# Writing a filter's zeros on two engines at the start, and moving chunk rows in two transfers

## The edit

The first half of `toep` is zeroed by GpSimd at the start of its stream, before its first wait for data. The second half is zeroed by ScalarE as its first operation, a copy of a constant with scale 0. SP waits for either under its own semaphore. In each chunk the rows and the results go in two transfers of 64 partitions x 2 x 256 values, where there were four of 64 x 256.

```diff
             for b in range(B):
                 ...
                 if b < 2:
-                    sp.wait_ge(s["toep_zero"], b + 1)
+                    sp.wait_ge(s["toep_zero_late" if b else "toep_zero"], 1)
                     load(2 * b)
                     load(2 * b + 1)
...
             def rows_in(n):
                 ...
                 for bb in range(2):
-                    for j in range(2):
-                        sp.dma_start(x_in[HH[bb], j, :], x4[2 * j + bb, n]).then_inc(s["x_in"], 16)
+                    sp.dma_start(x_in[HH[bb]], x4[bb::2, n].rearrange("j t c -> t j c")).then_inc(s["x_in"], 16)
             def rows_out(n):
                 sp.wait_ge(s["y_out"], n + 1)
                 for bb in range(2):
-                    for j in range(2):
-                        sp.dma_start(out4[2 * j + bb, n], y_out[HH[bb], j, :]).then_inc(s["stored"], 16)
+                    sp.dma_start(out4[bb::2, n].rearrange("j t c -> t j c"), y_out[HH[bb]]).then_inc(s["stored"], 16)
...
         def _(pool):
             ...
+            pool.memset(toep[:, 0:2], 0.0).then_inc(s["toep_zero"], 1)
             pool.wait_ge(s["half_set"], 3)
             ...
             for b in range(B):
                 for h in range(2):
                     a_power(b, h)
-                if b < 2:
-                    pool.memset(toep[:, 2 * b:2 * b + 2], 0.0).then_inc(s["toep_zero"], 1)
...
         def _(act):
+            act.wait_ge(s["half_set"], 3)
+            late = arena[:, A_V + A_T // 2:A_V + A_T]
+            act.activation(late, powers[:, 0, 0:1].broadcast_to((P, A_T // 2)), ACT.Copy, scale=0.0).then_inc(s["toep_zero_late"], 1)
             act.wait_ge(s["small_in"], 16)
```

More of the change, by code:

```diff
@@ L213, in build @@
             "g_step", "g_exp",
-            "toep_zero", *(f"toep{i}_in" for i in range(NB)), "fir_mm", "fir_prod", "fir_add", "fir_sum", "fir_turn", "fir_out", "fgate_mm", "fgate",
+            "toep_zero", "toep_zero_late", *(f"toep{i}_in" for i in range(NB)), "fir_mm", "fir_prod", "fir_add", "fir_sum", "fir_turn", "fir_out", "fgate_mm", "fgate",
             "beta_mm", "beta_T", "beta_out", "beta_in",
@@ L505, in _ @@
                 tail_step(n)
-            sp.wait_ge(s["stored"], 64 * N)
+            sp.wait_ge(s["stored"], 32 * N)
         @block.gpsimd
@@ L628, in output @@
                 pool.wait_ge(s["t3"], n + 1)
-                pool.wait_ge(s["stored"], 64 * n)
+                pool.wait_ge(s["stored"], 32 * n)
                 pool.tensor_tensor(y_out, t3, x1[:, n % 2], ALU.add).then_inc(s["y_out"], 1)
@@ L1343, in residual @@
                 dve.wait_ge(s["t1"], n * 1 + 1)
-                dve.wait_ge(s["x_in"], n * 64 + 64)
+                dve.wait_ge(s["x_in"], n * 32 + 32)
                 dve.wait_ge(s["y_out"], max(n - 1, 0))
```

## What the kernel has to compute

```python
def attn(h):                                   # h = layernorm(x)
    q, k, v = (silu(short_conv(h @ W.T, c)) for W, c in ((Wq, conv_q), (Wk, conv_k), (Wv, conv_v)))
    beta = sigmoid(h @ Wb.T)
    delta = delta_rule_chunkwise(q, k, v, beta)      # a scan over chunks with a carried state
    s, m, l = fir(v, fir_s), fir(v, fir_m), fir(v, fir_l)      # 3, 15 and 63 taps, per channel
    p = softmax((einsum(h, gate_w) + gate_b) / exp(log_temp))  # five gates, then mixed with eps
    o = p0 * s + p1 * m + p2 * l + p3 * delta + p4 * v
    return rmsnorm(o, norm_w) @ Wo.T

def ffn(h):                                    # h = layernorm(x); prev = h of the row before
    xr, xk = mu_r * h + (1 - mu_r) * prev, mu_k * h + (1 - mu_k) * prev
    return sigmoid(xr @ W_r) * (relu(xk @ W_k) ** 2 @ W_v)

x = x + layernorm(attn(layernorm(x)))
x = x + layernorm(ffn(layernorm(x)))
```

## Where the time went without the edit

| what | value |
|---|---|
| median of 3 runs | 650.09 us (649.5 to 651.35) |
| the profiled execution's own time | 647.69 us |
| its span | 645.9 us |
| TensorE busy | 558.2 us (86%) |
| VectorE busy | 483.4 us (75%) |
| GpSimd busy | 302.6 us (47%) |
| ScalarE busy | 282.3 us (44%) |
| mean granted TensorE clock | 0.95 of full speed |
| `arena<-x`, rows of the chunks | 64 transfers of 64 KB, median 2.4 us to landing |
| `out<-arena`, results | 64 transfers of 64 KB |

### Its profile

One profiled execution on the slowest core, in us unless ns is written; L12 is line 12 of the kernel. 1 busy time (PEld: TensorE's weight loads), 2 busy tenths in 40 slices (PEclk: granted clock), 3 DMA queues, 4 the chain that ended last, 5 costly groups with the idle time before them and its releaser, 6 DMA issues.

```text
span 645.9 us, 26569 instructions
## 1 busy us (share of the span) xinstructions
PE 558.2 (86%) x11052; PEld 450.6 (70%) x11052; DVE 483.4 (75%) x1198; ACT 282.3 (44%) x719; POOL 302.6 (47%) x377
## 2 busy tenths in 40 slices
PE   3678857999898979899999999999978999999963
PEld 2566645666676768777877878778767888888742
DVE  6899784655796835775969799797866888888763
ACT  2588881111465632453525445363433344433321
POOL 4411003777303700773606279361568856665332
PEclk9799998999999877797989999999989999999988
DMA  9369335797045154323323242332232133222101
GB/s 286 100 160 254 124 115 147 167 221 163 18 81 101 37 106 90 60 50 85 58 50 60 55 80 52 84 62 48 56 69 51 54 70 66 61 50 53 35 18 33
DMA packets 122951, 57.05 MB, mean 88 GB/s; under 512 B 92240, under 2 KB 114640, under 8 KB 122832
## 3 DMA queue, kind: packets, MB, share of 16 engines
q1 hardware_dynamic: 122832, 55.35, 37.6%
HBM read 36.36 MB, written 18.95 MB: 86 GB/s over the span
## 4 chain that ended last, share of the span: by engine, by line
PE 33%; DVE 22%; issue 19%; POOL 15%; SPq 4%; DMA 4%; ACT 2%; POOLq 0%; DVEq 0%; ACTq 0%
PE bank L1847 7%; PE bank L1618 6%; DVE cva L1106 5%; POOL arena L616 4%; PE bank L1697 3%; POOL arena L563 3%; POOL seq L607 3%; POOL seq L605 3%; PE bank L1840 3%; PE bank L1872 2%; DVE arena L1224 2%; DVE arena L1312 2%; DVE arena L1319 2%; DVE seq L1094 2%; PE bank L1532 2%
## 5 line engine op out<-in xcount | busy, mean ns | idle before, releaser
L616 POOL TENSOR_TENSOR arena<-arena,neg_half 128x2 f32<-128x2 f32 (+1 forms) x64 | 62.5, 977 | 177.1 <-DVE arena L1307 102.5
L1224 DVE SCALAR_TENSOR_TENSOR arena<-bank,small,arena 128x256 f32<-128x256 f32 x192 | 91.2, 482 | 18.4 <-ACT arena L854 13.7
L1198 DVE TENSOR_TENSOR seq<-bank,seq 128x384 f32<-128x384 f32 x64 | 35.2, 557 | 28.9 <-PE bank L1618 17.3
L1618 PE MATMUL bank<-arena 128*64 128x192 f32 x512 | 50.1, 338 | 5.0 <-DVE seq L1198 3.1
L535 POOL TENSOR_TENSOR seq<-seq 128x256 f32<-128x256 f32 x32 | 23.3, 728 | 53.4 <-DVE seq L1198 53.3
L563 POOL TENSOR_TENSOR arena<-seq,powers 128x16 f32<-128x16 f32 x16 | 47.5, 2970 | 0.0
L854 ACT ACTIVATE arena<-bank,small 128x256 f32<-128x256 f32 x64 | 29.9, 469 | 37.0 <-PE bank L1697 37.0
L1106 DVE SCALAR_TENSOR_TENSOR cva<-bank,small,cva 128x256 f32<-128x256 f32 x96 | 40.0, 477 | 7.7 <-ACT cva L732 7.4
L1618 PEld LDWEIGHTS bank<-arena 128*64 128x64 f32 x512 | 35.0, 139 | 14.3 <-issue 7.9
L1697 PE MATMUL bank<-arena,w_k 128*128 128x268 f32 x128 | 38.9, 442 | 3.3 <-DMA arena<-xnT_scratch 3.2
L1369 DVE SCALAR_TENSOR_TENSOR seq<-seq,small,arena 128x256 f32<-128x256 f32 x64 | 38.0, 646 | 0.3
(11 more groups left out here) (168 smaller groups left out, 1439.8 us busy)
## 6 DMA issues: line engine op xcount, KB each, us to landing
arena<-fl SPq DMA_DIRECT2D x32, 192.0 KB, 6.7
arena<-fms SPq DMA_DIRECT2D x32, 192.0 KB, 7.1
arena<-xnT_scratch SPq DMA_DIRECT2D x32, 134.0 KB, 2.7
gram_scratch<-arena SPq DMA_DIRECT2D x32, 128.0 KB, 2.4
arena<-v_scratch SPq DMA_DIRECT2D x32, 128.0 KB, 3.1
arena<-x SPq DMA_DIRECT2D x64, 64.0 KB, 2.4
out<-arena SPq DMA_DIRECT2D x64, 64.0 KB
xnT_scratch<-seq SPq DMA_DIRECT2D x2, 1027.0 KB, 6.6
```

The source lines that it names most:

```text
L616: pool.tensor_tensor(dst, src, half8 if k == U else neg_half[:, 0:k], ALU.pow).then_inc(s[dst_sem], 1)
L1198: nc.vector.tensor_tensor(fprod[:, q % (2 * FPAIRS), :], bank[fir_bank(q)][:, 0:2 * ROW], fgate[:, q // (TILES // 2), :], ALU.mult).then_i ...
L1224: nc.vector.scalar_tensor_tensor(cv[:, t], ps[:, :, j:j + C], conv_w[:, 1 - t // 2, t % 2, j:j + 1], cv[:, t], ALU.mult, ALU.add).then_inc ...
L1618: last = mm(out_[HH[i], hh], vwin[:, P * pr + 64 * hh + d, :], toep[:, g % NB, :, :, cin, :], start=True, stop=True)
```

## A guess before measuring

VectorE was taken to set the opening's pace, compute engines the chunks'. Gains of 2.4 + 2.1 + 0.9 = 5.4 us took 650.1 to 644.7, with a small allowance to 645.0 us, range 641.8 to 648.3.

## Timing with the edit

Faster: a run takes 1.4% less time than it did.

The kernel takes 640.22 us (median of 3 runs, 638.33 to 640.38) where it took 650.09: a ratio of 0.9861, 95% interval 0.9813 to 0.9909. The medians differ by 9.9 us; the ratio stands for a gain of 9.0, its interval for 5.9 to 12.2. A ratio here leaves out executions more than 1.5% above the fastest of their kernel, so it can differ from the quotient of the medians. The profiled execution took 640.38 us with a span of 638.6, so the two traces differ by 7.3 us and hold most, not all, of the gain.

The account below looks back on a forecast made before the run.

Parts of the forecast that it names:

- The stall: Opening, VectorE: normalising L1094 stands still during GpSimd's first memset (5.31 us); eight take 7.65 us, about 2.3 without it.
- The term for the first memset: Opening: without the stall under GpSimd's first memset, the convolution at L1106 can start some 2.4 us sooner.
- The term for the second memset: Second sequence's L1094 on VectorE: six operations took 3.82 us, 1.75 without the stall, so 2.1 us is lost.
- The early zeros: Opening: GpSimd's half from about 1 to 6.3 us, ScalarE's half, 5 us, during a transfer wait; nothing counted.
- the allowance for a stall of the statistics: Opening: early memset overlaps VectorE's first statistics, which might stall 1.5 us; forecast raised from 644.7 to 645.0 us.
- The end: After the last result: two fewer issues save 1.2 us, less 0.3 for a transfer of double size: 0.9 us.
- a store of double size: End of the kernel: a transfer of double size gives back an estimated 0.3 us of the 1.2 saved.
- The transfers brought nothing elsewhere: In the chunks: four fewer issues on the transfer queue bring no gain, since compute engines set the pace there.
- The way to the other side: Projections moved into TensorE's slower opening give back 4.5 us, larger transfers land later: 650.5 us; within 0.3% 0.12, slower 0.05.

## Afterwards

### Why the prediction was right and where it fell short

The prediction was 645.0 us with a range of 641.8 to 648.3; 640.22 was measured, below the range. The direction and the mechanism held, the size did not. **The main cause of the gain is that VectorE's normalising no longer stands still under GpSimd's memsets of 5.2 us, and that TensorE, no longer starved, keeps its clock.** In the traces this brings GpSimd's first operation for the third sequence, a mark of the opening's pace, from 39.42 to 33.20 us, and with the zeros moved alone the kernel took 640.16 us, ratio 0.9867 (0.9824 to 0.991). With the transfers merged alone the ratio was 1.0 (0.9957 to 1.0042).

- *The stall.* The prediction read it rightly: eight normalising operations took 7.65 us before and 2.83 after, where it reckoned 2.3. It is the memset and no late semaphore: made to begin only when GpSimd's operation for which the normalising waits (the power) was complete, it stretched the eight to 7.80 us again. The Trainium skill, "SBUF — State Buffer", section "Who interferes with whom", says that VectorE's `tensor_scalar` can take the port pair that it shares with GpSimd, and that whichever operation holds the pair blocks the other. The trace agrees: the `tensor_scalar` stalls, and the convolution (2.05 us for five) does not.

- *The term for the first memset, 2.4 us, is the step that failed.* It counted how much sooner the convolution could start and put TensorE's clock at nothing: the projection behind it kept its old length. What the stall also did was to leave TensorE idle for 3.99 us, after which the second projection ran at a granted clock of 0.50 (1.2 GHz) and took 3.79 us. After the change TensorE waits 1.24 us and the projection takes 1.99. Up to the second sequence's normalising (26.81 us before, 22.27 after) the first memset was thus worth 4.5 us: 2.7 from the convolution, 1.8 from the clock. That the idle time was the reason is shown by a run that filled it with unneeded matmuls and left the stall: the projection took 1.99 us. The Trainium skill, "TensorE: Matmul & The Clock Gate", section "HAM oscillation — how this bites in real kernels", tells of waits that let the clock fall so that the work behind them starts slow; the trace agrees at this place.

- *The term for the second memset, 2.1 us,* came out at 1.7 (the 6.2 us of the opening less 4.5); the six operations behind it take 2.02 us alone, where the prediction reckoned 1.75. That the two terms add holds only because both memsets go, which the prediction did not ask. With only the first memset moved, the second sequence's normalising came earlier and stood under the second memset for longer (5.61 us against 3.82), TensorE idled 2.69 us and fell to the low clock, and 1.0 us was left of the gain.

- *The early zeros cost nothing,* as forecast; the allowance for a stall of the statistics was not needed. Four statistics took 1.41 us under the early memset and 1.41 without, and ScalarE's half took 5.32 us of a wait for a transfer.

- *The end, 0.9 us,* came out at 0.7 (from the start of the last result's sum to the end of the span 5.5 us before, 4.8 after), though from a misread row: the store on the chain was that of the last but one result, not of the last. That a store of double size gives back 0.3 us no run shows by itself. The transfers brought nothing elsewhere that the runs show, as forecast.

- *The way to the other side,* projections moved forward into a slow opening, did not happen: the second projection, at 17.70 us instead of 20.44 and with 1.24 us of idle time ahead of it, ran at the full clock.

- *What the sum lacked altogether:* 1.0 us in the filter stage, where TensorE had waited 0.9 us for a load of bands and no longer does. Four loads queued ahead of it took 4.10 us to issue before and 3.24 after; that this belongs to the change is not shown.

The opening's 6.2, the filters' 1.0 and the end's 0.7 make 7.9, of which the spans of the two traces show 7.3. With 7.9 in place of its 5.4 the prediction would have come to 642.2, inside its range. The rest, down to 640.22, no trace accounts for and its cause stays open; it is within the spread, as the ratio's interval stands for a gain of 5.9 to 12.2 us.

### What to carry to other kernels

An idle time on the engine that a stall starves need not be the whole price: look at the granted clock of the work behind it, and price a stall with the slow matmuls that follow (here 1.8 us on top of 2.7). A large memset on GpSimd belongs where VectorE runs nothing that it holds up (here the normalising, not the statistics or the convolution), such as the first microseconds of the program, when all wait for the first load. Do not price one of two stalls in sequence by itself: moving one can push work under the other. Here one move was worth 1.0 us at the third sequence's start, both 6.2.

### What the runs showed of the hardware that was not expected

- With 3.2 us of unneeded matmuls in the opening the kernel was slower by 1.2% (ratio 1.0118, interval 1.0007 to 1.0228, four runs), some 8 us and more than they take. In the profiled run the mean granted clock was 0.932 (0.950 before), and from 350 to 440 us, long after them, it was 0.89 in each stretch of 30 us, where the kernel before had 1.00. One run with 5.5 us of them took 669.82 us, with 0.932 too. The changed kernel without them also has a chunk at 0.89, so that the matmuls are the reason is not shown; what would join them to chunks so much later was not tried and stays open.

- The first projection takes 3.79 us for eight matmuls in the traces before and after, twice the 1.99 of later ones, though the view by stretches gives a granted clock of 1.00 from 10 to 15 us. In the opening the length of known matmuls is the safer reading.

- Projections ran at the low clock after 2.69 us of idle TensorE, in two runs, and not after 1.48, 1.24 or 0.97 us. But the idle time just before does not settle the clock by itself. The same sixteen matmuls of the filter stage, behind the same idle time of 2.77 us, took 1.52 us in the kernel after and 2.83 with the transfers merged alone:

```profile
99.74 1.52 PE L1618 MATMUL bank<-arena 128*64 128x192 f32 x16 [2.77 <-DVE seq L1198]
...
107.29 2.83 PE L1616 MATMUL bank<-arena 128*64 128x192 f32 x16 [2.77 <-DVE seq L1196]
```
